# A layer loop spread over five engines: other lags and another order of its stages on each engine

## The chip, the cores and the metric

The kernel runs on one core of a Trainium2 chip. A core has TensorE (PE in the profile; PEld is its weight load), VectorE (DVE), ScalarE (ACT), GpSimd (POOL) and SyncE (SP), each with its own instruction queue, worked off in order. Engines wait for one another through semaphores. The metric is the device time of one execution in microseconds (us); lower is better.

## The reference, cut to what matters

Four sublayers are added to `x` of shape (64, 64, 128): a recurrent attention decoder, a mixture of experts, slot attention of three iterations, and a second mixture of experts. The change concerns the slot attention alone:

```python
for _ in range(T):                                    # T = 3
    prev = slots
    q = _ln(slots, lnq_g, lnq_b) @ wq + bq
    logits = jnp.einsum('bnd,bkd->bnk', k, q) / scale
    attn = jax.nn.softmax(logits, axis=-1) + EPS_ATTN
    attn = attn / jnp.sum(attn, axis=1, keepdims=True)
    upd = jnp.einsum('bnk,bnd->bkd', attn, v)
    slots = upd @ wu + bu + prev
    h = _ln(slots, lnm_g, lnm_b) @ w1 + b1
    slots = jax.nn.gelu(h, approximate=False) @ w2 + b2 + slots
    slots = _ln(slots + x_cls[:, None, :], lnp_g, lnp_b)
```

`slots` holds 4096 rows of 128 numbers. Each iteration has an attention half and an MLP half, and each half begins with a layer norm; a third norm (the post norm) ends the MLP half.

## The kernel before, in words

The 4096 rows are 32 tiles of 128 rows, in 8 groups of 4 tiles (128 partitions x 512 numbers). The slot attention is one unrolled loop, written once per engine by `layer` (its body is the diff's first hunk). It runs over 48 **items**: items 0 to 7 are the attention half of the first iteration on the 8 groups, items 8 to 15 its MLP half, items 16 to 23 the attention half of the second iteration, and so on. A stage with lag *l* handles item *s - l* in step *s*; within a step an engine takes its stages in the order in which they are listed. Steps exist on each engine by itself, as the order of its queue: an engine goes on as soon as the semaphores it asks for are there.

An **attention item** passes through these stages (lines of the kernel before, as the profile shows them):

- `z_stats` on DVE (L373 statistics, L377 their aggregate), `z_rstd` on POOL (L450, and a power in L451), `z_scale` on ACT (L845), four transposes on PE (L409), `keep_z` on ACT (L852)
- `attn_logits` on PE (L1053), `attn_max` on DVE (L646, L649, L650), `attn_exp` on ACT (L859), `attn` on DVE (L654, L657), `updates` on PE (L1063), `update` on DVE (L664, L669)

An **MLP item** has the same `z` stages, and then:

- `mlp_hidden` on PE (L1070), `gelu` on ACT (L866), `mlp` on PE (L1076)
- `stage_sums` on POOL (L456: slots plus a bias, for the addition), `add_mlp` on DVE (L676), which before the change goes straight on to the post norm's statistics (L373, L377)
- the post norm's `ln_rstd` on POOL (L384 to L387, the power in L386), `p_scale` on ACT (L872), `affine` on DVE (L682, L683)

What holds the order beside the data: every staging tile, PSUM bank and statistics tile of the loop exists twice (item *k* waits until item *k - 2* has left it), with one exception, the two banks of `updates`, which exist once: `updates(k)` waits for `update(k-1)`. `attn_exp(k)` writes the tile that `updates(k-2)` reads. `mlp` and `attn_logits` share banks: each waits until the scores of item *k - 2* are read. No DMA runs within the loop.

In the loop before, DVE takes in each step `update` (lag 4), `affine` (5), `z_stats` (0), `attn` (3), `add_mlp` with the statistics (4), `attn_max` (2). ACT takes `attn_exp` (3), `gelu` (3), `keep_z` (2), `z_scale` (1), `p_scale` (4); PE takes `attn_logits` (2), `updates` (3), `mlp` (3), `mlp_hidden` (2), transposes (1); POOL takes `z_rstd` (0), `stage_sums` (3), the post norm's `ln_rstd` (4).

Of the kernel before, what the change touches and what calls it, by code (L numbers as in the profile page):

```python
# [97 lines left out]
def program(nc, d, out):  # L98
    ctx = ExitStack()
    with ctx:  # L100
        def sb(name, shape, dt=F32):
            return ctx.enter_context(nc.sbuf_tensor(name, shape, dt))
# [6 lines left out]
        def sem(name):  # L109
            return ctx.enter_context(nc.semaphore(name))  # L110

        bank = [ctx.enter_context(nc.psum_tensor(f"bank{i}", [P, 512], F32)) for i in range(8)]
# [91 lines left out]
        ring = [[sb(f"ring{i}{u}", [P, 512]) for u in range(2)] for i in range(5)]  # L204
# [34 lines left out]
        def S(name):  # L239
            if name not in names:  # L240
                names[name] = sem(name)
            return names[name]
# [35 lines left out]
        ITEMS = 2 * ITERS * NG  # L278
# [17 lines left out]
        def after(eng, name, k, lead=2):  # L296

            wait_apart(eng, S(name), k + 1 + lead)
# [22 lines left out]
        def group(buf, n):  # L321
            return buf[:, ds(n * TPG, TPG)]

        def tile4(i, u):

            return ring[i][u][:].rearrange("p (q c) -> p q c", q=TPG)

        def bank4(i):
            return bank[i][:].rearrange("p (q c) -> p q c", q=TPG)
# [6 lines left out]
        def is_attn(k):  # L336
            return k // NG % 2 == 0

        def turn(k):

            return k // (2 * NG) * NG + k % NG

        def layer(attn_stages, mlp_stages):

            for step in range(ITEMS + 6):
                for fn, lag, kinds in attn_stages + mlp_stages:
                    k = step - lag  # L350
                    if 0 <= k < ITEMS and is_attn(k) in kinds:
                        fn(k, k % NG, k % 2)
        EACH, ATTN, MLP = (True, False), (True,), (False,)
# [26 lines left out]
        def ln_rstd(pool, own, mark, w, k, n, u, kept=False):  # L380

            after(pool, mark + "_z", k - 2)
            after(pool, mark + "_stats", k)
            own.do(pool.tensor_scalar(nm[w][u][:], mv[w][u][:, :, 0], -1.0, None, ALU.mult))  # L384
            own(pool.tensor_scalar(ve[w][u][:], mv[w][u][:, :, 1], EPS, None, ALU.add))  # L385
            own(pool.tensor_tensor(rs[w][u][:], ve[w][u][:], mhalf[:], ALU.pow))  # L386
            last = pool.tensor_tensor(nm[w][u][:], nm[w][u][:], rs[w][u][:], ALU.mult)  # L387
            if kept:
                own(last)
                pool.tensor_copy(group(rsa, n), rs[w][u][:])  # L390
                last = pool.tensor_copy(group(nma, n), nm[w][u][:])
            last.then_inc(S(mark + "_rstd"), 1)
# [11 lines left out]
        def ln_turn(pe, mark, k, n, u, src, ps):  # L404

            after(pe, mark + "_z", k)
            after(pe, mark + "_zT", k - 2)
            for q in range(TPG):
                last = pe.transpose(ps[:, q * C:(q + 1) * C], src[:, q * C:(q + 1) * C], ident[:])  # L409
            last.then_inc(S(mark + "_turned"), 1)  # L410


        def pool_rest(pool, own):
# [39 lines left out]
            def stage_sums(k, n, u):  # L453
# [1 line left out]
                after(pool, "mlp_added", turn(k) - 2)  # L455
                pool.tensor_tensor(tile4(3, u), group(slots, n), group(condb, n), ALU.add)\  # L456
                    .then_inc(S("sums_staged"), 1)
            layer([(z_rstd, 0, EACH)],
                  [(stage_sums, 3, MLP), (lambda k, n, u: ln_rstd(pool, own, "p", 1, turn(k), n, u), 4, MLP)])
            phase_end(pool, 9)  # L460

            prime(pool, "f_rstd", "zT_kept")
# [33 lines left out]
        def dve_rest(dve, own):  # L496
# [62 lines left out]
            for p in range(E0 // 2):  # L559
                u = p % 2  # L560
# [112 lines left out]
            def add_mlp(k, n, u):  # L673
                after(dve, "mlp", turn(k))
                after(dve, "sums_staged", turn(k))
                tt(group(slots, n), bank4(4 + u), tile4(3, u), ALU.add).then_inc(S("mlp_added"), 1)  # L676
                after(dve, "mlp_added", turn(k))
                ln_stats(dve, own, "p", 1, turn(k), n, u, slots)

            def affine(k, n, u):  # L680
                after(dve, "p_z", turn(k))
                own(tt(tile4(4, u), tile4(4, u), beside(ROW["p_g"]), ALU.mult))  # L682
                tt(group(slots, n), tile4(4, u), beside(ROW["p_b"]), ALU.add).then_inc(S("p_turned"), 1)  # L683
            layer([(update, 4, ATTN)],
                  [(affine, 5, MLP), (z_stats, 0, EACH), (attn, 3, ATTN), (add_mlp, 4, MLP), (attn_max, 2, ATTN)])
            phase_end(dve, 9)

            prime(dve, "f_stats", "zT_high")
# [38 lines left out]
            with dve.Fori(0, NG) as n:  # L727
                own.loop(n, E1 * TPG)
                for e in range(E1):
                    for f in range(FC):  # L730
                        k = e * FC + f
# [11 lines left out]
        def act_rest(act, own):  # L743
# [41 lines left out]
            for p in range(E0 // 2):  # L785
                u = p % 2
# [81 lines left out]
            def p_scale(k, n, u):  # L868
                after(act, "p_rstd", turn(k))
                rows_read(act, k - 2)  # L870
                for q in range(TPG):
                    last = act.activation(ring[4][u][:, q * C:(q + 1) * C], one(slots, n * TPG + q), ACT.Identity,  # L872
                                          bias=nm[1][u][:, q:q + 1], scale=rs[1][u][:, q:q + 1])
                last.then_inc(S("p_z"), 1)
            layer([(attn_exp, 3, ATTN)],
                  [(gelu, 3, MLP), (keep_z, 2, EACH), (z_scale, 1, EACH), (p_scale, 4, MLP)])
            phase_end(act, 9)

            prime(act, "f_z", "f_zT", "zT_high_kept")
# [17 lines left out]
            with act.Fori(0, NG) as n:  # L897
                for e in range(E1):
                    for f in range(FC):
                        k = n * units + e * FC + f  # L900
# [6 lines left out]
        def pe_rest(pe, own):  # L907
# [58 lines left out]
            for p in range(E0 // 2):  # L966
                u = p % 2
# [104 lines left out]
            def mlp(k, n, u):  # L1072
                after(pe, "gelu", turn(k))
                scores_read(pe, k - 2)
                for q in range(TPG):
                    last = mm(bank[4 + u][:, q * C:(q + 1) * C], ring[2][u][:, q * C:(q + 1) * C], W["w2"],  # L1076
                              start=True, stop=True)
                last.then_inc(S("mlp"), 1)
            layer([(attn_logits, 2, ATTN), (updates, 3, ATTN)],
                  [(mlp, 3, MLP), (mlp_hidden, 2, MLP),  # L1080
                   (lambda k, n, u: ln_turn(pe, "z", k, n, u, ring[0][u], bank[u]), 1, EACH)])
            phase_end(pe, 9)

            prime(pe, "f_turned", "f_router")
# [27 lines left out]
            with pe.Fori(0, NG) as n:  # L1112
                for e in range(E1):
                    for f in range(FC):
                        k = n * units + e * FC + f
# [530 lines left out]
```

## Time and profile before

| what | us |
|---|---|
| median of 3 runs (1424.78 to 1428.16) | 1425.76 |
| the profiled execution | 1427.19 |
| its span | 1425.4 |
| layer loop in the span | 712.3 to 1068.3 |

Over the whole span PE is busy 75%, DVE 57%, ACT 39%, POOL 39%. The profile is read from the layer loop alone: it has 24 attention items and 24 MLP items, and its steps are of two kinds that follow each other in blocks of eight. A timeline lists instructions in order of time; "x4" merges four that follow each other, and the bracket says how long the engine sat idle before and which work ended that.

### The profile page before, as it was taken

The numbers are of one execution on the slowest core, as the hardware profiler recorded it, in microseconds if no ns is written. First come the engines' busy times: TensorE is split into PE (matmuls) and PEld (weight loads), VectorE is DVE, ScalarE is ACT, GpSimd is POOL, SyncE is SP. The second block draws the span as 40 slices with busy tenths as digits, with TensorE's granted clock in tenths as the row PEclk, the third lists the DMA queues.
The fourth block names the chain that finished last, engine by engine and source line by source line (L and its number), as shares of the span: only waits on it lengthen the run. The fifth ranks groups of instructions, "written<-read, shape, count | busy, mean of one in ns | idle before, by whom it ended". The sixth has DMA issues, their size and how long they took to land. (4 is left out here: it accounts for less than half of the span.)

```text
span 1425.4 us, 33606 instructions
## 1 busy us (share of the span) xinstructions
PE 1070.5 (75%) x10272; PEld 841.9 (59%) x10272; DVE 815.4 (57%) x3166; ACT 558.1 (39%) x1645; POOL 557.2 (39%) x1139
## 2 busy tenths in 40 slices
PE   2899999999999655865766447436524699999997
PEld 2777777777776553253544335324314588888886
DVE  7655555555555558386566457457545455555554
ACT  5433333333333344356654455446434322222221
POOL 3398777777775130018624433432435100000000
PEclk8755555555555565887756656656655699999999
DMA  4000000000000110030000000000000000000001
GB/s 155 1 0 0 0 0 0 0 0 0 0 0 0 45 37 22 1 148 1 0 2 1 1 1 1 1 0 2 1 0 1 1 1 0 0 0 0 0 0 59
DMA packets 2870, 17.12 MB, mean 12 GB/s; under 512 B 897, under 2 KB 1025, under 8 KB 1921
## 3 DMA queue, kind: packets, MB, share of 16 engines
q1 hardware_dynamic: 2816, 16.52, 3.0%
q8 instruction: 20, 0.33, 0.1%
q14 instruction: 34, 0.27, 0.1%
HBM read 14.42 MB, written 2.10 MB: 12 GB/s over the span
## 5 line engine op out<-in xcount | busy, mean ns | idle before, releaser
L1109 PE MATMUL bank<-zT_high_,weights_halves 128*128 x512 | 165.1, 404 | 11.0 <-ACTq L294 11.0
L903 ACT ACTIVATE ring<-bank 128x512 f32<-128x512 f32 x128 | 76.6, 599 | 220.5 <-PE bank L1109 220.5
L1552 PE MATMUL bank<-awb,W1B 128*128 128x4 f16 x4096 | 150.2, 167 | 0.5 <-DVE awb L1418 0.5
L1552 PEld LDWEIGHTS bank<-awb,W1B 128*128 128x128 f16 x4096 | 131.2, 105 | 24.5 <-issue 21.6
L735 DVE TENSOR_TENSOR ring<-ring,bank 128x512 f32<-128x512 f32 x128 | 88.1, 688 | 72.5 <-ACT ring L903 39.2
L1493 ACT ACTIVATE h<-bank,b_h 128x32 f32<-128x32 f32 x128 | 36.7, 287 | 233.4 <-PE bank L1567 233.4
L1102 PEld LDWEIGHTS bank<-W1B,ring 128*128 128x128 f32 x1024 | 122.9, 192 | 4.3
L1102 PE MATMUL bank<-W1B,ring 128*128 128x128 f32 x1024 | 123.3, 275 | 0.0
L409 PE MATMUL bank<-ident,ring 128*128 128x128 f32 x288 | 68.6, 384 | 55.4 <-ACT ring L400 39.4
L1109 PEld LDWEIGHTS bank<-zT_high_,weights_halves 128*128 128x128 f32 x512 | 93.1, 191 | 28.0 <-issue 11.1
L723 DVE SCALAR_TENSOR_TENSOR X<-bank,R,X 128x128 f32 x256 | 72.1, 345 | 62.1 <-PE bank L1102 62.1
L1421 DVE TENSOR_REDUCE nmax<-bank 32x1 f32<-32x64 f32 x128 | 27.1, 212 | 133.7 <-PE bank L1573 133.7
L409 PEld LDWEIGHTS bank<-ident,ring 128*128 128x128 f32 x288 | 50.3, 202 | 87.0 <-issue 43.4
L1109 PE MATMUL bank<-zT_low,weights_halves 128*128 x256 | 100.9, 394 | 0.0
L1076 PE MATMUL bank<-wsq,ring 128*128 128x128 f32 x192 | 42.4, 389 | 74.0 <-ACT ring L866 74.0
L450 POOL TENSOR_SCALAR ve<-mv 128x4 f32<-128x4 f32 x48 | 11.8, 247 | 196.2 <-DVE mv L377 196.1
L1567 PE MATMUL bank<-comb,wsq 128*128 128x32 f32 x256 | 81.4, 412 | 7.7 <-DVE comb L1413 2.2
L1076 PEld LDWEIGHTS bank<-wsq,ring 128*128 128x128 f32 x192 | 36.2, 282 | 82.3 <-ACT ring L866 82.1
L872 ACT ACTIVATE ring<-R,nm,rs 128x128 f32<-128x128 f32 x96 | 39.5, 482 | 112.8 <-POOL nm L387 112.8
L1567 PEld LDWEIGHTS bank<-comb,wsq 128*128 128x128 f32 x256 | 64.2, 311 | 23.2 <-DVE comb L1413 20.4
L373 DVE BATCH_NORM_STATS2 bn<-R 128x6 f32<-128x128 f32 (+1 forms) x320 | 69.4, 280 | 6.4 <-ACTq L268 2.1
L682 DVE TENSOR_TENSOR ring<-ring,rows 128x512 f32<-128x512 f32 x24 | 16.6, 693 | 95.9 <-ACT ring L872 95.9
(314 smaller groups left out, 2525.4 us busy)
## 6 DMA issues: line engine op xcount, KB each, us to landing
X<-x_dram SPq DMA_DIRECT2D x4, 512.0 KB, 5.7
R<-ctxT_dram SPq DMA_DIRECT2D x1, 2048.0 KB, 12.5
R<-ctx_tok_dram SPq DMA_DIRECT2D x1, 2048.0 KB, 8.1
R<-condb_dram SPq DMA_DIRECT2D x1, 2048.0 KB, 8.3
W1B<-wgu_dram SPq DMA_DIRECT2D x1, 2048.0 KB, 13.4
out_dram<-X SPq DMA_DIRECT2D x1, 2048.0 KB, 6.3
W1B<-wgf_dram SPq DMA_DIRECT2D x1, 1024.0 KB, 5.5
W1B<-wdn_dram SPq DMA_DIRECT2D x1, 1024.0 KB, 15.2
```

The source lines that it names most:

```text
L373: own.do(dve.bn_stats(bn6[w][u][:, q], one(src, n * TPG + q)))
L409: last = pe.transpose(ps[:, q * C:(q + 1) * C], src[:, q * C:(q + 1) * C], ident[:])
L723: own.do(stt(one(X, j), bank[6 + e % 2][:, q * C:(q + 1) * C], one(cw, j)[:, e:e + 1], one(X, j), ALU.mult, ALU.add))
L735: tt(ring[2 + f][e % 2][:], ring[f][e % 2][:], bank[2 + f][:], ALU.mult).then_inc(S("prod"), 1)
L872: last = act.activation(ring[4][u][:, q * C:(q + 1) * C], one(slots, n * TPG + q), ACT.Identity, bias=nm[1][u][:, q:q + 1], scale=rs[1][u] ...
L903: act.activation(ring[f][e % 2][:], bank[f][:], ACT.Silu).then_inc(S("ffn_silu"), 1)
L1076: last = mm(bank[4 + u][:, q * C:(q + 1) * C], ring[2][u][:, q * C:(q + 1) * C], W["w2"], start=True, stop=True)
L1102: last = mm(bank[6 + e % 2][:, q * C:(q + 1) * C], ring[2 + f][e % 2][:, q * C:(q + 1) * C], wdn[:, e * FC + f, :], start=(f == 0), stop=( ...
L1109: last = mm(ps, wgu2[w_][:, e, at:at + P], zT2[z_][:, ds(n * 512, 512)], start=(i == 0), stop=(i == 2))
L1493: act.activation(h[a][:], psH[a], ACT.Tanh, bias=b_h[:]).then_inc(S(f"h_ready{a}"), 1)
L1552: last = mm(psC[g][:, 4 * p:4 * p + 4], EWp[i][:, g * (BG // 2) + p, :], awb[g][:, 2 * p:2 * p + 2, :].rearrange("p b k -> p (b k)"), star ...
L1567: mm(psH[a], W["WihT"], comb[a][:], start=False, stop=True, skip_group_check=True)\
```

## The change

`layer` takes one list of stages for each engine, runs two steps more, and the lists have new lags and orders. The post norm's statistics leave `add_mlp` and become a stage `p_stats`, one step behind it. No instruction of arithmetic is added or removed.

```diff
-        def layer(attn_stages, mlp_stages):
-            for step in range(ITEMS + 6):
-                for fn, lag, kinds in attn_stages + mlp_stages:
+        def layer(*stages):
+
+            for step in range(ITEMS + 8):
+                for fn, lag, kinds in stages:
                     k = step - lag
                     if 0 <= k < ITEMS and is_attn(k) in kinds:
                         fn(k, k % NG, k % 2)
...
-            layer([(z_rstd, 0, EACH)],
-                  [(stage_sums, 3, MLP), (lambda k, n, u: ln_rstd(pool, own, "p", 1, turn(k), n, u), 4, MLP)])
+            layer((lambda k, n, u: ln_rstd(pool, own, "p", 1, turn(k), n, u), 5, MLP), (z_rstd, 0, EACH),
+                  (stage_sums, 2, MLP))
...
                 tt(group(slots, n), bank4(4 + u), tile4(3, u), ALU.add).then_inc(S("mlp_added"), 1)
+
+            def p_stats(k, n, u):
                 after(dve, "mlp_added", turn(k))
                 ln_stats(dve, own, "p", 1, turn(k), n, u, slots)
...
-            layer([(update, 4, ATTN)],
-                  [(affine, 5, MLP), (z_stats, 0, EACH), (attn, 3, ATTN), (add_mlp, 4, MLP), (attn_max, 2, ATTN)])
+            layer((p_stats, 5, MLP), (z_stats, 0, EACH), (affine, 6, MLP), (attn, 6, ATTN), (update, 7, ATTN),
+                  (add_mlp, 4, MLP), (attn_max, 4, ATTN))
...
-            layer([(attn_exp, 3, ATTN)],
-                  [(gelu, 3, MLP), (keep_z, 2, EACH), (z_scale, 1, EACH), (p_scale, 4, MLP)])
+            layer((gelu, 3, MLP), (keep_z, 2, EACH), (attn_exp, 4, ATTN), (z_scale, 0, EACH), (p_scale, 4, MLP))
...
-            layer([(attn_logits, 2, ATTN), (updates, 3, ATTN)],
-                  [(mlp, 3, MLP), (mlp_hidden, 2, MLP),
-                   (lambda k, n, u: ln_turn(pe, "z", k, n, u, ring[0][u], bank[u]), 1, EACH)])
+            layer((attn_logits, 3, ATTN), (mlp, 3, MLP), (mlp_hidden, 2, MLP),
+                  (lambda k, n, u: ln_turn(pe, "z", k, n, u, ring[0][u], bank[u]), 1, EACH), (updates, 5, ATTN))
```

From L452 of the kernel before on, the same work has a line number lower by 2 or 3 after the change (L676 becomes L673, L456 becomes L453, L1076 becomes L1074).

VectorE, a step in the middle of an attention half; the last digit of a name is the buffer, so `attn_inv1` and `upd_inv1` belong to one item when it is the item of one step. Before:

```order
L664 RECIPROCAL upd_inv0<-bank6 128x2
L664 RECIPROCAL upd_inv0<-bank7 128x2
L669 SCALAR_TENSOR_TENSOR R23<-bank6,upd_inv0,R23 128x128 x2
L669 SCALAR_TENSOR_TENSOR R23<-bank7,upd_inv0,R23 128x128 x2
L373 BN_STATS bn600<-R23 128x6 x4
L377 BN_AGGR mv00<-bn600 128x2 x4
L654 RECIPROCAL attn_inv1<-sm1 128x4
L657 TENSOR_SCALAR ring41<-ring41,attn_inv1 128x64 x4
L646 TENSOR_REDUCE attn_top0<-bank4 128x4
L649 SCALAR_TENSOR_TENSOR attn_top0<-attn_top0,kb 128x4
L650 TENSOR_TENSOR mx0<-kb,attn_top0 128x4
L664 RECIPROCAL upd_inv1<-bank6 128x2
```

And now:

```order
L370 BN_STATS bn600<-R23 128x6 x4
L374 BN_AGGR mv00<-bn600 128x2 x4
L651 RECIPROCAL attn_inv0<-sm0 128x4
L654 TENSOR_SCALAR ring40<-ring40,attn_inv0 128x64 x4
L661 RECIPROCAL upd_inv1<-bank6 128x2
L661 RECIPROCAL upd_inv1<-bank7 128x2
L666 SCALAR_TENSOR_TENSOR R23<-bank6,upd_inv1,R23 128x128 x2
L666 SCALAR_TENSOR_TENSOR R23<-bank7,upd_inv1,R23 128x128 x2
L643 TENSOR_REDUCE attn_top0<-bank4 128x4
L646 SCALAR_TENSOR_TENSOR attn_top0<-attn_top0,kb 128x4
L647 TENSOR_TENSOR mx0<-kb,attn_top0 128x4
```

Before, `attn` of an item (`attn_inv1`) and its `update` (`upd_inv1`) had only an `attn_max` between them; now the `update` that follows an `attn` is that of the item before it, so between an item's own two stand an `update`, an `attn_max`, a `z_stats` and another `attn`.

VectorE, a step in the middle of an MLP half (`mv0` and a digit are the norm of the `z` stages, `mv1` and a digit the post norm's). Before:

```order
L682 TENSOR_TENSOR ring40<-ring40,rows 128x512
L683 TENSOR_TENSOR R23<-ring40,rows 128x512
L373 BN_STATS bn601<-R23 128x6 x4
L377 BN_AGGR mv01<-bn601 128x2 x4
L676 TENSOR_TENSOR R23<-bank5,ring31 128x512
L373 BN_STATS bn611<-R23 128x6 x4
L377 BN_AGGR mv11<-bn611 128x2 x4
L682 TENSOR_TENSOR ring41<-ring41,rows 128x512
```

And now:

```order
L370 BN_STATS bn610<-R23 128x6 x4
L374 BN_AGGR mv10<-bn610 128x2 x4
L370 BN_STATS bn601<-R23 128x6 x4
L374 BN_AGGR mv01<-bn601 128x2 x4
L681 TENSOR_TENSOR ring41<-ring41,rows 128x512
L682 TENSOR_TENSOR R23<-ring41,rows 128x512
L673 TENSOR_TENSOR R23<-bank5,ring31 128x512
```

Before, the statistics in buffer 1 (`mv11`) stood directly ahead of the `affine` that needs them (`ring41`); now the statistics of an item (`mv10`) are followed in the same step by the `affine` of the item before it (`ring41`), and its own comes a step later.

ScalarE, where an attention half ends and an MLP half begins. Before:

```order
L859 ACTIVATE ring41,sm1<-bank5,mx1 128x64 x4
L852 ACTIVATE ring10<-bank0 128x512
L845 ACTIVATE ring01<-R23,rs01 128x128 x4
L866 ACT_TABLE_LOAD
L866 ACTIVATE ring20<-bank2,b1f 128x512
```

And now:

```order
L865 ACT_TABLE_LOAD
L865 ACTIVATE ring20<-bank2,b1f 128x512
L851 ACTIVATE ring11<-bank1 128x512
L858 ACT_TABLE_LOAD
L858 ACTIVATE ring41,sm1<-bank5,mx1 128x64 x4
L844 ACTIVATE ring01<-R23,rs01 128x128 x4
L865 ACT_TABLE_LOAD
L865 ACTIVATE ring21<-bank3,b1f 128x512
```

The first `gelu` of the MLP half now stands ahead of the last `attn_exp`, so two more table loads stand at this place, in each of the three iterations.

## Rows read from the trace of the kernel before

**Rows 1.** Waits in the layer loop: engine, waiting line, releaser; total us, times, longest.

```profile
POOL ve L450 <- DVE mv L377: 196.1, 43, 11.9
ACT ring L872 <- POOL nm L387: 112.8, 24, 5.5
DVE ring L682 <- ACT ring L872: 95.9, 24, 4.6
```

**Rows 2.** Windows, the loop: length, then busy us of PE, PEld, DVE, ACT, POOL; granted clock.

```profile
712.00:1068.30 356.30, 187.57 (x1200) 135.46 (x1200) 204.97 (x984) 172.80 (x557) 132.68 (x216) 0.62 0.00 1
```

**Rows 3.** Timeline, one attention step: start us, us, engine, line, instruction.

```profile
736.51 0.24 DVE L664 RECIPROCAL upd_inv<-bank 128x2 f32<-128x2 f32 x2 [1.36 <-PE bank L1063]
738.05 0.87 DVE L373 BATCH_NORM_STATS2 bn<-R 128x6 f32<-128x128 f32 x4
738.20 1.12 PE L1053 MATMUL bank<-ring,R 128*64 128x64 f32 x16 [0.69 <-ACT ring L852]
739.26 0.15 DVE L654 RECIPROCAL attn_inv<-sm 128x4 f32<-128x4 f32 x1
740.09 0.42 DVE L646 TENSOR_REDUCE attn_top<-bank 128x4 f32<-128x256 f32 x1
740.24 1.99 PE L1063 MATMUL bank<-R,ring 64*64 64x129 f32 x16 [0.92 <-DVE ring L657]
740.75 0.16 DVE L650 TENSOR_TENSOR mx<-kb,attn_top 128x4 f32<-128x4 f32 x1
742.27 0.24 DVE L664 RECIPROCAL upd_inv<-bank 128x2 f32<-128x2 f32 x2 [1.36 <-PE bank L1063]
```

**Rows 4.** Timeline, one MLP step.

```profile
777.23 0.69 DVE L682 TENSOR_TENSOR ring<-ring,rows 128x512 f32<-128x512 f32 x1 [4.21 <-ACT ring L872]
778.56 0.87 DVE L373 BATCH_NORM_STATS2 bn<-R 128x6 f32<-128x128 f32 x4
779.69 1.91 PE L1070 MATMUL bank<-ring,w1f 128*128 128x512 f32 x2
779.76 0.66 DVE L676 TENSOR_TENSOR R<-bank,ring 128x512 f32<-128x512 f32 x1
780.00 0.23 POOL L450 TENSOR_SCALAR ve<-mv 128x4 f32<-128x4 f32 x1 [4.49 <-DVE mv L377]
780.45 0.88 DVE L373 BATCH_NORM_STATS2 bn<-R 128x6 f32<-128x128 f32 x4
781.33 1.29 POOL L456 TENSOR_TENSOR ring<-R 128x512 f32<-128x512 f32 x1
781.36 0.38 DVE L377 BATCH_NORM_AGGREGATE mv<-bn 128x2 f32<-128x6 f32 x4
781.39 1.06 PE L409 MATMUL bank<-ident,ring 128*128 128x128 f32 x4
784.68 1.65 ACT L872 ACTIVATE ring<-R,nm,rs 128x128 f32<-128x128 f32 x4 [5.27 <-POOL nm L387]
786.36 0.69 DVE L682 TENSOR_TENSOR ring<-ring,rows 128x512 f32<-128x512 f32 x1 [4.62 <-ACT ring L872]
786.95 2.08 PE L1076 MATMUL bank<-wsq,ring 128*128 128x128 f32 x8 [4.50 <-ACT ring L866]
```

**Rows 5.** Timeline, PE at the higher clock, first MLP item.

```profile
767.85 1.16 PE L1076 MATMUL bank<-wsq,ring 128*128 128x128 f32 x8 [0.34 <-ACT ring L866]
```

**Rows 6.** Timeline, VectorE and GpSimd at the same time, two places.

```profile
728.57 1.05 POOL L451 TENSOR_TENSOR rs<-ve,mhalf 128x4 f32<-128x4 f32 x1
...
729.25 0.16 DVE L649 SCALAR_TENSOR_TENSOR attn_top<-attn_top,kb 128x4 f32<-128x4 f32 x1
...
826.98 1.28 POOL L456 TENSOR_TENSOR ring<-R 128x512 f32<-128x512 f32 x1
...
827.83 0.45 DVE L649 SCALAR_TENSOR_TENSOR attn_top<-attn_top,kb 128x4 f32<-128x4 f32 x1
```

**Rows 7.** Timeline, the loop's first and last VectorE work, and the first `attn_max`.

```profile
712.31 0.87 DVE L373 BATCH_NORM_STATS2 bn<-R 128x6 f32<-128x128 f32 x4 [2.15 <-ACTq L268]
...
719.44 0.42 DVE L646 TENSOR_REDUCE attn_top<-bank 128x4 f32<-128x256 f32 x1 [3.51 <-PE bank L1053]
...
1067.57 0.69 DVE L683 TENSOR_TENSOR R<-ring,rows 128x512 f32<-128x512 f32 x1
```

**Rows 8.** Timeline, a table load of ACT.

```profile
880.82 1.28 ACT L866 ACT_TABLE_LOAD   x1
```

## The prediction

> **What bounds the kernel now.** I read the longest waits first, then the windows, then the timeline of one step of each kind. In the layer loop POOL waits 196 us for DVE's statistics, ACT 113 us for POOL's post norm, and DVE 96 us for ACT's `p_scale` [rows 1]: three engines wait for each other in a ring, and none is full. In 356.3 us DVE is busy 205, PE 188, ACT 173, POOL 133 [rows 2]. So the loop is bound by the length of its rings, and the nearest limit behind them is DVE's work.
>
> *Attention step, 5.76 us* (742.27 - 736.51 [rows 3]). DVE does `update` (736.51 to 738.05: 1.54), `z_stats` (to 739.26: 1.21), `attn` (to 740.09: 0.83), `attn_max` (to 740.91: 0.82), in sum 4.40, and then sits idle for 1.36: its next instruction is the `update` of the item whose `attn` it has just finished, and PE's `updates` in between take 1.99.
>
> *MLP step, 9.13 us* (786.36 - 777.23 [rows 4]). DVE does `affine` (1.33), `z_stats` (1.20), `add_mlp` (0.69), post norm statistics (780.45 to 781.74: 1.29), in sum 4.51, and idles 4.62. In the idle time POOL first ends `stage_sums` and then does the post norm's roots (781.33 to 784.68: 3.35 for both), ACT does `p_scale` (1.65), and only then DVE's `affine` may start. POOL's own work per step is 4.68, from 780.00 to 784.68.
>
> **The change part by part.** The loop lasted from 712.31 to 1068.26, 355.9 us [rows 7].
>
> *Attention steps.* `attn` and its `update` are now a whole step apart, so PE's 1.99 lies beside DVE's other work. The remaining ring is `updates(k)`, `update(k)`, `updates(k+1)` (one pair of banks): 1.99 + 1.54 = 3.5, below 4.40. PE's three groups take 1.12 + 1.99 + 1.06 = 4.17 at the lower clock [rows 3, 4], just below as well. `attn_exp(k)` has two buffers and needs `updates(k-2)`, which PE ends 1.21 + 0.83 + 1.54 + 1.99 = 5.6 after the step's start; ACT's `z_scale` queued behind it is wanted by PE only a step later. So DVE's 4.40 sets the step.
>
> *MLP steps.* The post norm's statistics now open a step, and the `affine` behind them is that of the item before. From statistics to `affine` the way is 1.29 + about 2 + 1.65 = 5 us, and a step and 2.5 us are there for it. The ring that remains goes over two items: `add_mlp` 0.69, POOL 3.35, `p_scale` and `gelu` to the start of `mlp` 2.27 (784.68 to 786.95), `mlp` 2.08: 8.4 for two steps, 4.2 each. `p_scale` stands last in ACT's step and waits for a POOL stage of the next one; behind it are queued `gelu`, `keep_z` and the next `z_scale`, which PE and so `add_mlp` wait for, and that is this ring. DVE's 4.51 and POOL's 4.68 are above it.
>
> DVE's work as a whole: 24 x 4.40 + 24 x 4.51 = **213.8**. To this I add what DVE must wait:
>
> - *POOL in full MLP steps*, in which all four MLP stages run on DVE and nothing else: five per iteration, 15. At least POOL's 0.2 above DVE. But POOL is now busy all the time that DVE is, and the two hinder each other. `attn_max`'s L649, with two inputs in SBUF, takes 0.16 normally; beside POOL's L456 it took 0.45 and ended when that ended [rows 6]. `affine` is two such instructions (1.33 per step), which before ran while POOL was idle. If all of it shuts POOL out, 0.2 + 1.33 = 1.5 per step. Beside POOL's power (1.05) L649 took its 0.16, undisturbed, so for 2.1 of POOL's 4.7 there is no collision; I take 0.8, about the middle: 15 x 0.8 = 12 (3 to 23).
> - *Attention to MLP*, three times. In three steps PE has work of both kinds, at the lower clock `attn_logits` 1.12 + `mlp_hidden` 1.91 + transposes 1.06 + `updates` 1.99 = 6.1, then twice the same with `mlp` 2.08 for `attn_logits`, 7.0: in sum 20.2, against DVE's 4.40 + 4.27 + 5.56 = 14.2. At the higher clock `mlp` took 1.16 for 2.08 [rows 4, 5]; at that ratio PE needs 11.3 and costs nothing. ACT gets two more table loads of 1.28 there [rows 8], 2.6 in all. Between 0 and 6.0 I take 4, near the middle, as the first MLP item before ran at the higher clock but ACT's loads have little beside them: 12 (0 to 18).
> - *MLP to attention*, twice: `attn` waits for the first `attn_exp` in short steps; 1 each: 2 (0 to 4).
> - *Start.* The first `attn_max` came 7.1 us after the first statistics [rows 7]; DVE now has five `z_stats`, 6.0, ahead of it, and some short steps after: 3 (0 to 6).
> - *End.* Without `z_stats` DVE has 3.3 in four steps whose ring is 4.2: 4; then statistics, roots and `p_scale` (5 us) with one `affine` (1.33) beside them, 2.5 idle: 7 (3 to 10).
>
> Sum: 213.8 + 12 + 12 + 2 + 3 + 7 = **249.8**, that is 106 less. The profiled execution took 1427.2, so 1321; the median of the runs shown is 1.4 lower, so **1320**. With all low ends 219.8 (1290), with all high ends 274.8 (1345). Arithmetic, DMAs and the other stages stay, at no cost; a DMA queue is not moved past.
>
> On the collisions the Trainium skill speaks against the change. Its page "SBUF — State Buffer", section "Who interferes with whom", says that a VectorE instruction with two SBUF inputs and a GpSimd instruction that reads SBUF exclude each other for the whole instruction. L649 beside L456 agrees (0.45 for 0.16); beside the power it does not (0.16 within 1.05). Taken to the letter it is the second rival.
>
> **The rivals.**
>
> 1. *PE stays at the lower clock and sets the MLP step.* The clock granted in the loop is 0.62 [rows 2], and MLP steps had `mlp` at 2.08. Then PE needs 2.08 + 1.91 + 1.06 = 5.05 in full steps, and collisions come on top of that with 0.5: 15 x 1.04 = 16 for 12, and 18 for 12 at the transitions: +10, **1330**, to 1350 if PE also loses its thin margin in attention (0.23 of 4.40). Against it: PE's gaps close, and before, the stretch without gaps had 1.16.
> 2. *Any POOL instruction and `affine` exclude each other, the power too.* Full steps take 4.68 + 1.33 = 6.0, 15 x 1.5 = 23 for 12: **1332**. For it L649 beside L456, against it L649 beside the power.
> 3. *The change doesn't do what it says for the MLP half*: some two-buffer wait that I overlooked keeps the post norm's way within a step, which stays at 9.13. Then only attention gains, 24 x 1.36 = 33, less 12 at the transitions: **1405**. If PE's margin takes that too, no change. Against it: I went through each two-buffer wait, and all reach back two items.
> 4. *Slower: ACT's `p_scale` closes the ring over one item.* If the `gelu` queued behind a `p_scale` is the one on which the very next `add_mlp` hangs, each MLP step is POOL 3.35, way to `mlp` 2.27, `mlp` 2.08, `mlp_hidden` 1.91, transposes 1.06, `add_mlp` 0.69: 11.4 for 9.13, 24 x 2.2 = +54, less 33 of attention, plus 12: +33, **1459**. It decides from 10.0 us per MLP step on. Against it: by the lags, `p_scale` is at item *s - 4* where the next `gelu` is at *s - 2*.
>
> **How the numbers follow.** Forecast 0.62, first rival 0.15, second 0.12, third 0.06, no change (the third with attention's gain lost) 0.02, fourth 0.03. The likeliest's own range is 1290 to 1345; half of the first rival's spread lies above that, and both extremes of the sum ask for five terms at one end at once. So 1298 to 1356 leaves out some 2 in 10: the third and fourth rivals, the no-change case, and the outer ends. Faster than no change by over 0.2% (about what a measurement of this kernel can tell): 0.62 + 0.15 + 0.12 + 0.06 = 0.95; the same 0.02; slower 0.03.
>
> **What would show it.** In the profile after, attention steps of 4.4 to 4.6 us and full MLP steps of 4.7 to 6.0; POOL's wait for DVE's statistics and DVE's wait for `p_scale` small instead of 196 and 96 us; `affine` or POOL's small instructions longer than 0.69 and 0.23 where they meet; three table loads at each transition from attention to MLP. The prediction is wrong if MLP steps stay near 9 us, if PE's `mlp` stays at 2.08 with PE busy through the step, or if the loop's length comes outside 228 to 286 us.

## The result and the profile after

The kernel after takes **1298.23 us** (median of 4 runs, 1297.85 to 1298.69), the kernel before beside it 1426.48: ratio 0.910 [0.9085, 0.9117]. It is faster by 128 us where 106 were forecast; the forecast of 1320 was 22 too long. The time lies 0.2 above the low end of the range, 1298, where single runs differ by 0.8. The profiled execution took 1298.69, its span 1296.9.

The windows of the layer loop show where the time went [rows 2, 7] (length, then busy us of PE, PEld, DVE, ACT, POOL; then the granted clock):

```profile
712.00:938.80 226.80, 145.56 (x1200) 106.97 (x1200) 202.32 (x984) 178.11 (x563) 145.32 (x216) 0.81 0.01 1
```

The loop starts where it did (712.01 for 712.31) and lasts 226.7 us for 355.9: 129.2 less, so all of the gain is here. DVE does the same 984 instructions and is now busy 202 of 227 us. PE's 1200 matmuls need 146 us for 188, as the granted clock went from 0.62 to 0.81. POOL's 216 instructions need 12.6 us *more*, 145.3 for 132.7.

DVE's waits in the loop, before 95.9 for `p_scale` alone [rows 1] (waiting line, releaser; total us, times, longest):

```profile
DVE ring L681 <- ACT ring L871: 5.8, 3, 3.2
DVE R L673 <- PE bank L1074: 5.0, 7, 1.3
...
DVE attn_top L643 <- PE bank L1051: 1.7, 1, 1.7
DVE R L673 <- DVE R L666: 1.5, 7, 0.2
```

Behind the loop's first instruction these are all of DVE's waits: 14.0 us together. The ring of three engines is open, and DVE's work sets the loop. POOL and ACT still wait, but for work that DVE does as fast as it can:

```profile
POOL ve L447 <- DVE mv L374: 48.8, 19, 10.7
...
ACT ring L871 <- POOL nm L384: 29.4, 20, 4.7
```

An attention step of DVE in the timeline, to be held against [rows 3] (start us, us, engine, line, instruction):

```profile
732.99 0.42 DVE L643 TENSOR_REDUCE attn_top<-bank 128x4 f32<-128x256 f32 x1
...
735.76 0.23 DVE L661 RECIPROCAL upd_inv<-bank 128x2 f32<-128x2 f32 x2
...
737.29 0.42 DVE L643 TENSOR_REDUCE attn_top<-bank 128x4 f32<-128x256 f32 x1
```

From `attn_max` to `attn_max` it is 4.30 for 5.76, and the `update` (735.76) no longer waits 1.36 for PE.

Two full MLP steps, to be held against [rows 4]:

```profile
766.30 0.68 DVE L673 TENSOR_TENSOR R<-bank,ring 128x512 f32<-128x512 f32 x1
...
770.70 0.69 DVE L673 TENSOR_TENSOR R<-bank,ring 128x512 f32<-128x512 f32 x1
...
773.80 1.28 DVE L681 TENSOR_TENSOR ring<-ring,rows 128x512 f32<-128x512 f32 x1
775.11 0.69 DVE L682 TENSOR_TENSOR R<-ring,rows 128x512 f32<-128x512 f32 x1
775.72 0.68 DVE L673 TENSOR_TENSOR R<-bank,ring 128x512 f32<-128x512 f32 x1
```

From `add_mlp` to `add_mlp` the first takes 4.40, with no wait; the second 5.02, since the first half of `affine` (L681) lasts 1.28 for its usual 0.66. GpSimd in that time:

```profile
773.24 1.29 POOL L453 TENSOR_TENSOR ring<-R 128x512 f32<-128x512 f32 x1
774.62 0.56 POOL L381 TENSOR_SCALAR nm<-mv 128x4 f32<-128x4 f32 x1
775.25 0.64 POOL L382 TENSOR_SCALAR ve<-mv 128x4 f32<-128x4 f32 x1
```

L681 began while `stage_sums` (L453) ran, and ended 0.55 behind it (775.08 for 774.53); POOL's two small instructions, 0.24 and 0.23 by themselves, took 0.56 and 0.64 beside the two instructions of `affine`.

Over the ten full steps of the first two iterations (761.90 to 786.11 and 834.40 to 859.22) a step is 4.90 on average, 0.50 above DVE's 4.40.

### The profile page after: what moved, and what is told of

It is laid out like the page before. It is cut to its first block and busy times, and to the rows that moved or that the text cites. A ratio compares the mean times of both kernels' runs of the same rounds, so it can differ in the third digit from the quotient of the medians.

```text
span 1296.9 us, 33612 instructions
## 1 busy us (share of the span) xinstructions
PE 1035.1 (80%) x10272; PEld 819.3 (63%) x10272; DVE 814.2 (63%) x3166; ACT 564.1 (43%) x1651; POOL 570.5 (44%) x1139
## 5 line engine op out<-in xcount | busy, mean ns | idle before, releaser
L1106 PEld LDWEIGHTS bank<-zT_high_,weights_halves 128*128 128x128 f32 x512 | 93.4, 191 | 28.3 <-issue 11.2
L406 PE MATMUL bank<-ident,ring 128*128 128x128 f32 x288 | 60.4, 347 | 46.7 <-ACT ring L397 33.9
L406 PEld LDWEIGHTS bank<-ident,ring 128*128 128x128 f32 x288 | 44.8, 184 | 69.0 <-issue 29.7
L1074 PE MATMUL bank<-wsq,ring 128*128 128x128 f32 x192 | 34.8, 337 | 37.2 <-ACT ring L865 37.2
L844 ACT ACTIVATE ring<-R,rs 128x128 f32<-128x128 f32 x192 | 61.3, 403 | 3.6 <-POOL rs L448 3.6
L383 POOL TENSOR_TENSOR rs<-ve,mhalf 128x4 f32<-128x4 f32 x56 | 60.7, 1084 | 4.7
L1570 PE MATMUL bank<-wat,h 128*32 128x64 f32 x256 | 53.7, 313 | 11.2
L1486 ACT ACTIVATE expd<-bank,nmax 32x64 f32<-32x64 f32 x128 | 39.1, 306 | 49.6 <-DVE nmax L1418 49.6
```

Source lines behind the costliest of these rows:

```text
L844: last = act.activation(ring[0][u][:, q * C:(q + 1) * C], one(slots, n * TPG + q), ACT.Copy, scale=rs[0][u][:, q:q + 1])
L1106: last = mm(ps, wgu2[w_][:, e, at:at + P], zT2[z_][:, ds(n * 512, 512)], start=(i == 0), stop=(i == 2))
L1570: mm(psL[a], h[a][:], wat[:, 1, :], start=False, stop=True).then_inc(S(f"logits_ready{a}"), 1)
```

## The experiments

The change has five parts, one list for each engine but SP and the new stage, and the forecast named two of them as the gain: `update` a step behind its `attn`, and `affine` a step behind its statistics. The theory: these two bring almost all, and what is lost is lost to collisions of DVE and POOL in SBUF. The rivals: the parts that the forecast priced at nothing (ACT's and PE's order, the statistics as a stage of their own) are needed too, or the lengthened instructions cost nothing. Ratios below are to runs of the kernel before on the same chip. Kernels made from the kernel before have its line numbers or up to two more, those made from the kernel after have its own, or up to five more (L676 and L673 are `add_mlp`, L682 and L681 the first half of `affine`).

### One move at a time, and both

`e1_update_behind_attn`: DVE's list of the kernel before, `update` moved.

```diff
-            layer([(update, 4, ATTN)],
-                  [(affine, 5, MLP), (z_stats, 0, EACH), (attn, 3, ATTN), (add_mlp, 4, MLP), (attn_max, 2, ATTN)])
+            layer([],
+                  [(affine, 5, MLP), (z_stats, 0, EACH), (attn, 3, ATTN), (update, 4, ATTN), (add_mlp, 4, MLP),
+                   (attn_max, 2, ATTN)])
```

> The kernel before with one move alone: on VectorE `update` stands behind `attn` in the list, with the same lag 4, so that the `update` that follows an `attn` is that of the item before. My theory (what counted in attention steps was that an item's `attn` and `update` were neighbours on VectorE): attention steps go from 5.76 us to 4.4 to 5.0, MLP steps stay at 9.13, the kernel takes 1396 to 1408 us. Rival (the new lags of the other engines are needed): attention steps stay above 5.5 us, 1420 to 1426 us.

Measured: 1405.47, ratio 0.984 [0.9815, 0.9863]. The timeline of its attention steps:

```profile
738.04 0.23 DVE L664 RECIPROCAL upd_inv<-bank 128x2 f32<-128x2 f32 x2
...
741.75 0.18 DVE L654 RECIPROCAL attn_inv<-sm 128x4 f32<-128x4 f32 x1 [0.17 <-ACT ring L860]
...
742.62 0.23 DVE L664 RECIPROCAL upd_inv<-bank 128x2 f32<-128x2 f32 x2
```

The step is 4.58: the wait for `updates` is gone, and a small one for `attn_exp` stands in its place (24 times, 6.7 us in all).

`e2_affine_step_later`: `affine` alone a step later. With `affine` at lag 6 its item is still at work when the next attention item comes, so `attn`, `update`, `attn_exp` and `updates` move by one step with it.

```diff
-            layer([(update, 4, ATTN)],
-                  [(affine, 5, MLP), (z_stats, 0, EACH), (attn, 3, ATTN), (add_mlp, 4, MLP), (attn_max, 2, ATTN)])
+            layer([(update, 5, ATTN)],
+                  [(affine, 6, MLP), (z_stats, 0, EACH), (attn, 4, ATTN), (add_mlp, 4, MLP), (attn_max, 2, ATTN)])
...
-            layer([(attn_exp, 3, ATTN)],
+            layer([(attn_exp, 4, ATTN)],
...
-            layer([(attn_logits, 2, ATTN), (updates, 3, ATTN)],
+            layer([(attn_logits, 2, ATTN), (updates, 4, ATTN)],
```

> The kernel before with `affine` one step later (lag 6 for 5), and only what that forces, since `attn_exp` of item k overwrites what `affine` of item k-2 reads: `attn` lag 4, `update` 5, `attn_exp` 4, `updates` 4. The `update` still comes directly behind its own `attn`. My theory (the post norm's ring was closed within a step by the place of `affine` alone): MLP steps go from 9.13 us to 4.5 to 5.5, attention steps stay at 5.6 to 5.9, 1320 to 1342 us. Rival (POOL's, ScalarE's and TensorE's new orders are needed): MLP steps above 7 us, 1375 us or more.

Measured: 1356.38, ratio 0.950 [0.9472, 0.9522]. The timeline of its MLP steps shows `add_mlp` every 5.31 us instead of 9.13:

```profile
782.27 0.66 DVE L676 TENSOR_TENSOR R<-bank,ring 128x512 f32<-128x512 f32 x1
...
787.57 0.66 DVE L676 TENSOR_TENSOR R<-bank,ring 128x512 f32<-128x512 f32 x1
```

That was as expected, but the total is 14 us above the expected range. DVE's waits in its loop say where:

```profile
DVE upd_inv L664 <- PE bank L1063: 30.2, 24, 2.1
DVE attn_top L646 <- PE bank L1053: 11.2, 8, 3.5
...
DVE attn_inv L654 <- ACT ring L859: 7.6, 4, 3.6
```

The 30.2 is the attention ring, untouched here [rows 3]; the 11.2 and 7.6 stand largely where one half passes into the other. So the passages cost more than I thought, and the order of ACT and PE matters there.

`e3_both_moves`: the second's edits, with DVE's list as in the first.

```diff
+            layer([],
+                  [(affine, 6, MLP), (z_stats, 0, EACH), (attn, 4, ATTN), (update, 5, ATTN), (add_mlp, 4, MLP),
+                   (attn_max, 2, ATTN)])
```

> Both moves in the kernel before: `affine` one step later with what that forces, and `update` behind `attn`. My theory (two places on VectorE carry the change, the other lags and orders are worth little): 1300 to 1318 us, that is the sum of the two moves. Rival (the deeper lags are needed for the two to work together): above 1340 us.

Measured: 1325.38, ratio 0.927 [0.9256, 0.9289]: 104 of the 128 us (0.073 of 1426.5), a little more than the 23 and 72 of the two alone. Attention steps are 4.30, MLP steps 5.31. So the two moves are the bulk, as the theory has it, but 24 us are missing: the time lies above the 1318 that I had left for it, and below the rival's 1340.

### The statistics a step behind the addition

`e6_stats_with_addition`: the kernel after, with the statistics put back behind `add_mlp`.

```diff
                 tt(group(slots, n), bank4(4 + u), tile4(3, u), ALU.add).then_inc(S("mlp_added"), 1)
-
-            def p_stats(k, n, u):
                 after(dve, "mlp_added", turn(k))
...
-            layer((p_stats, 5, MLP), (z_stats, 0, EACH), (affine, 6, MLP), (attn, 6, ATTN), (update, 7, ATTN),
+            layer((z_stats, 0, EACH), (affine, 6, MLP), (attn, 6, ATTN), (update, 7, ATTN),
```

> The changed kernel with the post norm's statistics put back directly behind `add_mlp` (lag 4). My theory: between the last stage of a step and the first of the next nothing stands, so in full MLP steps VectorE's queue is the same as without the edit; only where an `attn_max` ends the step do they change places: 1296 to 1301 us. Rival (the statistics' own step is what opened the ring): MLP steps above 6 us, 1340 us or more.

Measured: 1300.05, ratio 0.909 [0.9068, 0.9106], the interval around that of the change. The new stage gives nothing by itself: at the end of a step or at the start of the next, the statistics follow `add_mlp` in DVE's queue all the same. What opened the ring is `affine` at lag 6.

### The collisions

`e7_rows_in_psum`: the kernel after, with the gain and shift rows of the post norm copied once to free columns of the two PSUM banks of `updates`. From the second group on, `affine` reads its rows there, so that only one of its inputs lies in SBUF; the first group of each iteration still reads SBUF, as `updates` then still uses the banks. Nothing else is changed.

```diff
-                own(tt(tile4(4, u), tile4(4, u), beside(ROW["p_g"]), ALU.mult))
-                tt(group(slots, n), tile4(4, u), beside(ROW["p_b"]), ALU.add).then_inc(S("p_turned"), 1)
+                gain, shift = p_rows if n else (ROW["p_g"], ROW["p_b"])
+                own(tt(tile4(4, u), tile4(4, u), beside(gain), ALU.mult))
+                tt(group(slots, n), tile4(4, u), beside(shift), ALU.add).then_inc(S("p_turned"), 1)
+            after(dve, "kq_kept", NG - 1)
+            p_rows = [bank[6 + i][:, 2 * (C + 1):2 * (C + 1) + C] for i in range(2)]
+            own.do(dve.tensor_copy(p_rows[0], ROW["p_g"]))
+            own(dve.tensor_copy(p_rows[1], ROW["p_b"]))
```

> The changed kernel with the post norm's two rows (p_g, p_b) copied once into free columns of PSUM, from where `affine` reads them, except for the first item of each half; so 21 of 24 `affine` have one SBUF input. Theory 1 (VectorE and GpSimd hinder each other through instructions with two SBUF inputs): none of the 21 lasts longer than 0.70 us, GpSimd's busy time in the loop falls from 145 to about 135 us, 1289 to 1294 us. Theory 2 (full MLP steps are set by the way over GpSimd, ScalarE and TensorE, collisions or not): the instructions are shorter but the time is 1296 to 1299 us.

Measured: 1292.42, ratio 0.906 [0.9032, 0.9077], about 6 us below the change, and the fastest kernel of this study. Its full MLP steps in the timeline are 4.39 and 4.41, and `affine` keeps its length; POOL's busy time in the loop falls from 145.3 to 133.8:

```profile
768.71 0.68 DVE L673 TENSOR_TENSOR R<-bank,ring 128x512 f32<-128x512 f32 x1
771.81 0.65 DVE L682 TENSOR_TENSOR ring<-ring,bank 128x512 f32<-128x512 f32 x1
773.10 0.68 DVE L673 TENSOR_TENSOR R<-bank,ring 128x512 f32<-128x512 f32 x1
776.19 0.65 DVE L682 TENSOR_TENSOR ring<-ring,bank 128x512 f32<-128x512 f32 x1
777.51 0.69 DVE L673 TENSOR_TENSOR R<-bank,ring 128x512 f32<-128x512 f32 x1
```

`e8_moves_rows_in_psum`: the same edit in the kernel with the two moves, there without the first and the last group (`p_rows if 0 < n < NG - 1`).

> The two moves in the kernel before (e3_both_moves, 1325 us, whose MLP steps of 5.31 us held an `affine` of 1.38 us beside GpSimd's `stage_sums` each time), with the two rows read from PSUM, except for the first and last item of each half. Theory 1 (the collision is what makes the step 5.31): MLP steps of 4.4 to 4.75 us, 1312 to 1318 us. Theory 2 (the old order on GpSimd and ScalarE makes it): MLP steps stay at 5.1 to 5.4 us, 1322 to 1327 us.

Measured: 1315.61, ratio 0.922 [0.9189, 0.9241], some 8 us below the two moves. This pair shows the collision at its fullest. With the rows in SBUF, DVE and then POOL, every step alike (5.31):

```profile
772.34 1.38 DVE L682 TENSOR_TENSOR ring<-ring,rows 128x512 f32<-128x512 f32 x1
773.76 0.69 DVE L683 TENSOR_TENSOR R<-ring,rows 128x512 f32<-128x512 f32 x1
```

```profile
771.91 1.27 POOL L456 TENSOR_TENSOR ring<-R 128x512 f32<-128x512 f32 x1
773.26 0.56 POOL L384 TENSOR_SCALAR nm<-mv 128x4 f32<-128x4 f32 x1
773.90 0.64 POOL L385 TENSOR_SCALAR ve<-mv 128x4 f32<-128x4 f32 x1
```

With the rows in PSUM, POOL's queue, where the step is 4.60 (771.79 to 776.39):

```profile
771.79 1.29 POOL L456 TENSOR_TENSOR ring<-R 128x512 f32<-128x512 f32 x1
773.17 0.24 POOL L384 TENSOR_SCALAR nm<-mv 128x4 f32<-128x4 f32 x1
773.49 0.23 POOL L385 TENSOR_SCALAR ve<-mv 128x4 f32<-128x4 f32 x1
...
776.39 1.30 POOL L456 TENSOR_TENSOR ring<-R 128x512 f32<-128x512 f32 x1
```

In the first, POOL's add holds DVE's L682 (1.38 for 0.66), and DVE's two `affine` instructions hold POOL's two small ones (0.56 and 0.64 for 0.24 and 0.23). These 0.73 of POOL on top of its 4.60 make 5.33: the 5.31 of the step. So POOL, which has no idle time in these steps, is their bound, and the collision adds 0.7 to it.

### ACT's order at a passage

`e4_gelu_behind_exp`: the kernel after, with `gelu` behind `attn_exp` in ACT's list, so that one table load stands at a passage instead of three.

```diff
-            layer((gelu, 3, MLP), (keep_z, 2, EACH), (attn_exp, 4, ATTN), (z_scale, 0, EACH), (p_scale, 4, MLP))
+            layer((keep_z, 2, EACH), (attn_exp, 4, ATTN), (gelu, 3, MLP), (z_scale, 0, EACH), (p_scale, 4, MLP))
```

> The changed kernel with `gelu` behind `attn_exp` in ScalarE's list, so that one table load stands at each change from attention to MLP for three. My theory (VectorE's work covers ScalarE there; the term of 4 us per transition was too large): within 3 us of the changed kernel's 1298. Rival (the two extra loads are on the path): 6 x 1.28 = 7.7 us less, 1288 to 1294 us.

Measured: 1306.68, ratio 0.915 [0.9127, 0.9175], slower than the change by some 7 us. Both expectations missed. The timeline of its first passage:

```profile
745.40 0.42 DVE L643 TENSOR_REDUCE attn_top<-bank 128x4 f32<-128x256 f32 x1
...
751.83 0.69 DVE L673 TENSOR_TENSOR R<-bank,ring 128x512 f32<-128x512 f32 x1 [2.26 <-PE bank L1074]
```

The first `gelu` now waits behind the `attn_exp` of a later attention item, and `mlp` and `add_mlp` wait for it: 6.43 from the last `attn_max` to the first `add_mlp`, where the change takes 4.38 (745.90 to 750.28). At the two other passages `add_mlp` waits 2.56 and 2.04. The two table loads of 1.28 [rows 8] that this saves have room on ACT; the place of `gelu` has none.

### What else brings the 24 us

`e9_moves_deep_attn`: the two moves with the change's deeper attention pipeline, but ACT's and PE's orders of before (on DVE also `z_stats` ahead of `affine`, as in the change).

```diff
-                  [(affine, 6, MLP), (z_stats, 0, EACH), (attn, 4, ATTN), (update, 5, ATTN), (add_mlp, 4, MLP),
-                   (attn_max, 2, ATTN)])
+                  [(z_stats, 0, EACH), (affine, 6, MLP), (attn, 6, ATTN), (update, 7, ATTN), (add_mlp, 4, MLP),
+                   (attn_max, 4, ATTN)])
...
-            layer([(attn_logits, 2, ATTN), (updates, 4, ATTN)],
+            layer([(attn_logits, 3, ATTN), (updates, 5, ATTN)],
```

> The two moves in the kernel before, and the attention half with the changed kernel's lags (`attn_logits` 3, `attn_max` 4, `attn` 6, `update` 7, `updates` 5), all else as before. Theory 1 (what the two moves alone lack is mostly the stall where an MLP half changes to attention, about 14 us over both changes, where `attn` waits for an `attn_exp` that was asked for one step ago): no wait of `attn` for `attn_exp` over 0.5 us, MLP steps still 5.3, 1308 to 1316 us. Theory 2 (GpSimd's and ScalarE's orders make the rest): 1321 to 1327 us.

Measured: 1326.11, ratio 0.929 [0.9267, 0.9319]: no gain over the two moves, within the second theory's range. But the steps are not the same: five full MLP steps take 5.02 on average (769.50 to 794.61) for 5.31, where the first theory had 5.3; the place of `z_stats` is all that differs in the lists of those steps. What this gains is lost elsewhere. DVE's waits in the loop:

```profile
DVE R L676 <- PE bank L1077: 24.0, 14, 4.2
DVE attn_top L646 <- PE bank L1054: 9.0, 5, 3.3
```

The wait for `attn_exp` (7.9 in the two moves) is gone, and a new one of 24.0 for `mlp` has come. I put it down to ACT, as with `gelu` behind `attn_exp`, and the next run is to show that.

`e10_deep_attn_gelu_first`: that kernel with ACT's list of the change.

```diff
-            layer([(attn_exp, 4, ATTN)],
-                  [(gelu, 3, MLP), (keep_z, 2, EACH), (z_scale, 1, EACH), (p_scale, 4, MLP)])
+            layer([],
+                  [(gelu, 3, MLP), (keep_z, 2, EACH), (attn_exp, 4, ATTN), (z_scale, 0, EACH), (p_scale, 4, MLP)])
```

> Theory 1: of the two moves with the deeper attention pipeline (1326.1 us) the loss against the change lies at the passage from attention to MLP, where `gelu` stands in ACT's queue behind an `attn_exp` of a deeper item, and `mlp` and then `add_mlp` behind that `gelu`: DVE's L676 waited 24.0 us there over 14 steps. With ACT's list in the order of the change (`gelu`, `keep_z`, `attn_exp`, `z_scale` with lag 0, `p_scale`) that wait should fall to about the change's 5.0 us: 1326.1 - 24.0 + 5.0 = 1307 or below, 1296 to 1308, the change's own time within it. Theory 2: the rest (POOL's sums one step ahead and its roots behind z's, the statistics as a stage of their own, PE's `updates` last) is what the change still has: then ACT's order gives back little, 1316 to 1326.

Measured: 1316.45, ratio 0.922 [0.919, 0.9247], outside what the first theory gave and at the low end of the second's range (1316 to 1326); of the parts that the second names, PE's `updates` turns out to be the one that counts. ACT's list took away the wait at `attn_max` (9.0 to 1.9), some 10 us of time, but not the one that I had put down to it:

```profile
DVE R L676 <- PE bank L1077: 23.7, 13, 4.2
...
DVE attn_top L646 <- PE bank L1054: 1.9, 2, 1.7
```

The timeline of PE at the first passage shows the real holder:

```profile
756.91 1.98 PE L1064 MATMUL bank<-R,ring 64*64 64x129 f32 x16 [3.18 <-DVEq L671]
758.82 1.83 PE L1077 MATMUL bank<-wsq,ring 128*128 128x128 f32 x8
```

`updates` (L1064) stands ahead of `mlp` (L1077) in PE's list, and waits 3.18. It needs its item's `attn`, and the two banks, which the `update` of the item before gives back (L671 is the signal at its end). DVE does both only in its next step, and `update` is the later of the two; it ends at 756.71:

```profile
755.58 1.13 DVE L669 SCALAR_TENSOR_TENSOR R<-bank,upd_inv,R 128x128 f32<-128x128 f32 x4
```

DVE's `add_mlp` then waits 3.98 for that `mlp`. The expectations of the next two runs name `attn` alone; the place of `updates` is what they test.

`e11_updates_last_too`: that kernel with `updates` as the last entry of PE's list, as in the change. `e12_updates_ahead_of_mlp`: the change with that one entry put back.

```diff
-            layer([(attn_logits, 3, ATTN), (updates, 5, ATTN)],
-                  [(mlp, 3, MLP), (mlp_hidden, 2, MLP),
-                   (lambda k, n, u: ln_turn(pe, "z", k, n, u, ring[0][u], bank[u]), 1, EACH)])
+            layer([(attn_logits, 3, ATTN)],
+                  [(mlp, 3, MLP), (mlp_hidden, 2, MLP),
+                   (lambda k, n, u: ln_turn(pe, "z", k, n, u, ring[0][u], bank[u]), 1, EACH), (updates, 5, ATTN)])
```

> Theory 1: what is left in the run with ACT's order put right (1316.5 us) is PE's order: at the passage from attention to MLP PE waits 1.71 and 3.18 us for `attn` at `updates`, with `mlp` queued behind it, and DVE's L676 then waits 3.01 and 3.98 us for that `mlp`, 23.7 us in all. With `updates` as the last entry of PE's list that wait should fall to about 5 us: 1316.5 - 18.7 = 1298, range 1294 to 1302. Theory 2: the parts that are then still undone (the statistics as a stage of their own, POOL's sums one step earlier, `affine` behind z's statistics) carry the rest: 1308 or more.

> The change whole, with one entry of PE's list put back: `updates` ahead of `mlp`, as before. Theory 1 (PE's order is one of the parts that make the passage to MLP cheap): `mlp` again waits behind `updates` for `attn`, twice to three times some 3 to 4 us per passage at three passages: 1308 to 1320. Theory 2 (ACT's order alone does it, as its `gelu` is early in either case): 1296 to 1303.

Measured: 1298.83, ratio 0.909 [0.9071, 0.9115], the time of the change; and 1315.18, ratio 0.920 [0.9173, 0.9227], slower by 16 us than the one before it, on the same chip. The first theory holds in both. The wait for `mlp` in the one and in the other:

```profile
DVE R L676 <- PE bank L1077: 4.4, 7, 1.3
```

```profile
DVE R L673 <- PE bank L1074: 24.9, 14, 4.2
```

With this the change is accounted for. The first of these two kernels still has POOL's old list and the statistics behind the addition, and it is as fast as the change: these two parts are worth nothing that can be measured. (`affine` behind z's statistics, which its second theory counts as undone, it has already.) The two moves give 104 us; the deeper attention pipeline with `z_stats` ahead of `affine`, ACT's list and PE's list give the other 24, and only together (the first alone 0, with ACT's list some 10, with PE's 18 more). The place of `z_stats` was not tried by itself.

## Why the prediction was right, and where its sum was too long

**The bound.** Right: after the change DVE's work sets the loop, and the rings no longer do. POOL's, ACT's and DVE's waits fell from 196, 113 and 96 to 49, 29 and 6 [rows 1].

**The two steps that carry the gain.** Right in mechanism, shown each by itself (attention 5.76 to 4.58, MLP 9.13 to 5.31), and in the change 4.30, and 4.40 in steps without a collision. But the forecast gave the second to the statistics that "now open a step" and to `affine` together; it is `affine` alone.

**Its own signs.** One of them says that the forecast was wrong: the loop was to take 228 to 286 us, and it takes 226.7. Attention steps of 4.30 also lie below the 4.4 to 4.6 named there. That the time is within the range all the same, by 0.2, is luck: the rest of the execution, 1071.2 before, took 1072.0.

**The sum**, term by term, against 226.7 measured:

| term | sum | measured | from |
|---|---|---|---|
| DVE's work | 213.8 | 208.8 | 24 x 4.30 + 24 x 4.40 |
| POOL in full MLP steps | 12 | 5.0 | 10 x 0.50, with 2.2 of waits for `mlp` |
| attention to MLP | 12 | 2.0 | waits of DVE, 3 times some 0.6 |
| MLP to attention | 2 | 0 | no wait |
| start | 3 | 1.7 | one wait, 1.68 |
| end | 7 | 8.7 | waits 8.0, longer `affine` 0.7 |
| | 249.8 | 226.2 | |

The steps that failed are sizes, four of them:

- *Attention to MLP, 4 each.* The forecast took the middle between PE at the higher clock (0) and at the lower (6). What it cost was near 0. At the first passage the granted clock is 0.90, and the first `mlp` takes 1.16, not 2.08. PE there, and the window around it:

```profile
748.24 1.16 PE L1074 MATMUL bank<-wsq,ring 128*128 128x128 f32 x8 [0.82 <-ACT ring L865]
```

```profile
745.00:762.00 17.00, 13.41 (x96) 9.12 (x95) 15.63 (x79) 16.49 (x42) 11.64 (x18) 0.90 0.01 2
```

  The clock alone does not explain it: in a window at the third passage (891.0 to 907.5) it is 0.77, one `mlp` takes 2.08 (899.29), and DVE's waits are no longer, 0.21 three times. The table loads that were part of these 4 us are the price of `gelu` ahead of `attn_exp`, and without them the passage is dearer.
- *POOL in full steps, 0.8 each, 15 times.* In the two iterations where these steps are complete they cost 0.50 on average. The first two of a block of five cost nothing (4.40 each from 761.90) or little (4.40 and 4.56 from 834.40): POOL comes in waiting for DVE (0.99 ahead of its add at 762.74), and its add holds `affine` only from the third on. Of the 5.0 some 2.0 are longer L681, and 2.2 are three waits for `mlp`:

```profile
781.71 0.69 DVE L673 TENSOR_TENSOR R<-bank,ring 128x512 f32<-128x512 f32 x1 [0.59 <-PE bank L1074]
...
848.87 0.69 DVE L673 TENSOR_TENSOR R<-bank,ring 128x512 f32<-128x512 f32 x1 [0.60 <-PE bank L1074]
...
859.22 0.69 DVE L673 TENSOR_TENSOR R<-bank,ring 128x512 f32<-128x512 f32 x1 [1.02 <-PE bank L1074]
```

  Each stands behind an `mlp` of 1.80 to 2.07, near or at its length at the lower clock. With the rows in PSUM an `mlp` still takes 2.08 and 2.07 (775.40 and 840.59), and no full step has such a wait. So I read them as a cost of the collisions too: they make the work ahead of `mlp` late. With the two moves the first `affine` of a block is met already, and the excess over 4.40 is 0.91 in every full step, near the forecast's 0.8. And 15 was a miscount: in the last iteration four of the five have no `z_stats`, and they were priced under *End* already.
- *DVE's work.* The forecast took the work of a step up to the end of `attn_max` and of the post norm's statistics (740.91 and 781.74), behind which DVE stood idle, and got 4.40 and 4.51. Without the idle time a step takes 4.30 and 4.40, mostly because the next instruction begins before the profile ends the one ahead of it (L681 at 773.80, where L374 ends at 773.88). That is 5 us in 48 steps.
- *MLP to attention, 1 each.* DVE has no wait there that its list of waits shows.

**The rivals.** PE at the lower clock: around the full steps the granted clock is 0.88 and 0.76 in the first two iterations (762 to 790, 834 to 860), so its condition holds in part; five of their ten `mlp` take 1.80 to 2.07. Of its price the three waits above are left, 2.2 us, and PE doesn't set the step. POOL and `affine` excluding each other: for POOL's add and its two small instructions it is true, shown by the two runs with the rows in PSUM; for the power it is mostly not (mean 1.06 and 1.11 for 1.04). The MLP half unchanged, and `p_scale` closing the ring over one item: neither is seen.

**What was priced at nothing, and was not nothing.** The forecast gave no price to the order of ACT's and PE's lists at the passages, as the change's own order makes it free. That came out right for the change, but the forecast did not see how much hangs on it: with `gelu` behind `attn_exp`, or with `updates` ahead of `mlp`, the kernel takes 7 and some 16 us more. It also said of ACT that its extra table loads cost up to 2.6 there; the order that brings them pays.

## What to carry to other kernels

When engines wait for each other in a ring and none is full, look for the consumer that stands in the same step as its producer, and move it one step later; what each step then takes is the work of the fullest engine, read from the distance of repeated starts and not up to the end of a last instruction. At the place where two kinds of work meet, ask of each queue which instruction with slack stands ahead of one without: there the order decides, even against two extra table loads. Where VectorE and GpSimd are both near full, try one input of VectorE's two-input instructions in PSUM; here it gave 6 and 8 us.

## What the runs showed of the hardware

- *Two engines lengthen each other in a locked pattern.* With the two moves, every full MLP step has the same collision (median of L682 1.38 over 24), and the step is 5.31 where DVE alone needs 4.40 and POOL alone 4.60. The Trainium skill, page "SBUF — State Buffer", section "SBUF: two separate sides", says that whichever of a VectorE instruction with two SBUF inputs and a GpSimd instruction that reads SBUF starts first has the shared ports for its whole instruction, and that the other blocks. The trace agrees for POOL's 128x512 add (1.38 for 0.66) and for its small instructions, and with one input in PSUM both keep their lengths (0.65; 0.24 and 0.23).
- *The power differs.* It takes 1.04 for 128x4, and DVE's small instruction with two inputs runs unhindered within it [rows 6]. So does a whole L681 of 0.66:

```profile
764.75 1.04 POOL L383 TENSOR_TENSOR rs<-ve,mhalf 128x4 f32<-128x4 f32 x1
...
765.00 0.66 DVE L681 TENSOR_TENSOR ring<-ring,rows 128x512 f32<-128x512 f32 x1
```

  But five powers of the loop began 0.13 to 0.14 us after an `affine` instruction and took 1.44 or 1.45, the first of them here:

```profile
770.09 0.69 DVE L682 TENSOR_TENSOR R<-ring,rows 128x512 f32<-128x512 f32 x1
```

```profile
770.22 1.45 POOL L383 TENSOR_TENSOR rs<-ve,mhalf 128x4 f32<-128x4 f32 x1
```

  With the rows in PSUM no power of the loop takes over 1.05. So a power is held at its start, while once it runs it holds nobody; the second half is a reading of these rows, not tried by itself.
- *The granted clock was higher in the shorter loop.* It rose from 0.62 to 0.81, between the two levels that the durations of `mlp` show (1.16 and 2.08), and PE's busy time fell by 42 us with the same 1200 matmuls. PE was idle for 81 us of the loop instead of 169, but no run here shows that this is the reason.
